# Idle-time matrix products of TensorE ahead of the MLP: 24 products of 128 columns become 9 of 256 or 384

## The diff under test

`keep_busy` gets a width. The two groups of 9 products of 128 columns become 3 products of 384 columns each; the group of 2 becomes 1 of 256; the group of 4 becomes 2 of 256. The columns of each group stay the same (1152, 1152, 256 and 512). In instructions as the trace counts them, 48 matmuls and 48 weight loads become 18 and 18, so 60 fewer stand ahead of the later code of TensorE. The fillers behind the MLP, which call the helper with its default width, stay as they are.

```diff
-            def keep_busy(products, b, at=0):
-
-
-                zeros = nc.const_aps.tensor(0.0, [128, 128], F32)
+            def keep_busy(products, b, at=0, wide=1):
+
+                zeros = nc.const_aps.tensor(0.0, [128, 128 * wide], F32)
                 for _ in range(products):
-                    nc.tensor.matmul(bank[b][0:32, at:at + 128], zeros[:, 0:32], zeros, start=True, stop=True)
-
-            keep_busy(9, 4)
+                    nc.tensor.matmul(bank[b][0:32, at:at + 128 * wide], zeros[:, 0:32], zeros, start=True, stop=True)
+
+            keep_busy(3, 4, wide=3)
             pe.wait_ge(S["mean_made"], 1)
...
                 project(j)
-            keep_busy(9, 4)
+            keep_busy(3, 4, wide=3)
             scores(0)
...
-            keep_busy(2, PROB[2])
+            keep_busy(1, PROB[2], wide=2)
             project_out(0)
...
-                keep_busy((0, 4)[j], SCORE[3])
+                keep_busy((0, 2)[j], SCORE[3], wide=2)
             pe.wait_ge(S["m1_fold"], 1)
```

## The computation

```python
def reference(x, ...):              # x is (16, 96, 16, 16), float32
    x = window_attention_block(x)   # RMS norm, shifted 8x8 windows, 8 heads, residual; RMS norm, MLP with gelu, residual
    x = depthwise_conv(x)           # 3x3, weights rounded to powers of two, fixed-point input
    x = gate(x)                     # sigmoid(logits of pooled mean, max, min + x)
    return nnmf_block(x)            # below; then layer norm, MLP with gelu, residual

def nnmf_conv(x, w):                # 6 groups, 3x3
    h = full(1 / cout)
    for _ in range(25):
        recon = conv2d(h, wt, HEADS)
        h = h * conv2d(x / maximum(recon, EPS), wp, HEADS)
        h = h / maximum(h.sum(axis=1, keepdims=True), EPS)
    return h
```

## Where the time went without the edit

| | us |
|---|---|
| median of 3 runs | 200.85 (200.81 to 201.27) |
| the profiled execution's own time | 201.3 |
| its span, slowest core (cores 197.9 to 199.5) | 199.5 |
| TensorE matmul busy | 187.1 (94%), 5900 instructions |
| TensorE weight load busy | 160.2 (80%), 5900 instructions |
| VectorE busy | 146.0 (73%) |
| ScalarE busy | 102.4 (51%) |
| GpSimd busy | 11.1 (6%) |
| all fillers, L921 to the image banks | 7.2, 42 instructions, mean 335 ns |

### Its profile

How to read it: one execution, slowest core, us unless ns; L and a number is a source line. 1 busy time by engine, 2 the same in 40 slices (tenths; PEclk the granted TensorE clock), 3 DMA queues, 4 the chain that set the end, 5 groups by cost and what they waited for, 6 DMA issues and landing times.

```text
span 199.5 us, 12932 instructions; the slowest of 8 cores (197.9 to 199.5 us)
## 1 busy us (share of the span) xinstructions
PE 187.1 (94%) x5900; PEld 160.2 (80%) x5900; DVE 146.0 (73%) x614; ACT 102.4 (51%) x365; POOL 11.1 (6%) x23
## 2 busy tenths in 40 slices
PE   8999999999889999999999999999999999999994
PEld 6748579668778888988888889888888898888762
DVE  2799888675767777787777777877777778777552
ACT  2686674473345445445454454454544544555182
POOL 5350700000000000000000000000000000000000
PEclk9999999999999999999999999999999999999999
DMA  2791000000000000000000000000000000000001
GB/s 75 122 283 45 5 0 0 5 3 3 3 3 2 0 0 0 0 0 0 3 0 0 0 0 0 0 0 2 0 0 0 2 0 0 2 0 0 7 0 39
DMA packets 1489, 3.01 MB, mean 15 GB/s; under 512 B 288, under 2 KB 800, under 8 KB 1472
## 3 DMA queue, kind: packets, MB, share of 16 engines
q1 hardware_dynamic: 1360, 2.69, 5.7%
q10 hardware_dynamic: 112, 0.11, 0.2%
HBM read 2.60 MB, written 0.20 MB: 14 GB/s over the span
## 4 chain that ended last, share of the span: by engine, by line
PE 75%; ACT 14%; DVE 6%; issue 3%; DVEq 0%
PE image L1101 26%; PE image L1082 21%; PE sums L1116 9%; ACT ry L516 4%; ACT image L514 4%; PE image L921 3%; DVE hf L857 3%; ACT sums L522 3%; PE image L1131 3%; ACT sums L520 2%; PE image L1278 1%; PE image L967 1%; PE image L1053 1%; PE image L959 1%; PE sums L959 1%
## 5 line engine op out<-in xcount | busy, mean ns | idle before, releaser
L1082 PE MATMUL image<-hf,band 64*64 64x64 f32 x2352 | 61.2, 221 | 7.1 <-DVE hf L857 6.1
L1082 PEld LDWEIGHTS image<-hf,band 64*64 64x64 f32 x2352 | 52.2, 134 | 12.7 <-DVE hf L857 9.4
L1101 PE MATMUL image<-nf,band 64*64 64x64 f32 x2400 | 58.0, 221 | 0.2
L1101 PEld LDWEIGHTS image<-nf,band 64*64 64x64 f32 x2400 | 52.3, 134 | 2.2 <-issue 0.5
L514 ACT ACTIVATE image<-image 128x162 f32<-128x162 f32 (+1 forms) x96 | 24.6, 257 | 43.0 <-PE image L1082 40.3
L831 DVE SCALAR_TENSOR_TENSOR rt<-image,ry 128x162 f32<-128x162 f32 (+1 forms) x96 | 27.1, 282 | 19.2 <-ACT ry L516 17.9
L1116 PE MATMUL sums<-hf,con 128*64 128x64 f32 x600 | 32.0, 234 | 0.1
L850 DVE SCALAR_TENSOR_TENSOR hf<-image,hf 128x128 f32<-128x128 f32 (+1 forms) x100 | 25.4, 254 | 8.3 <-PE image L1101 7.2
L857 DVE SCALAR_TENSOR_TENSOR hf<-sums,hf 128x128 f32<-128x128 f32 (+1 forms) x100 | 25.3, 254 | 6.1 <-ACT sums L522 5.4
L1116 PEld LDWEIGHTS sums<-hf,con 128*64 128x64 f32 x600 | 23.6, 136 | 5.8 <-DVE hf L850 0.3
L843 DVE SCALAR_TENSOR_TENSOR nf<-rt,ru 128x162 f32<-128x162 f32 (+1 forms) x96 | 27.0, 281 | 1.7
(11 more groups left out here) (190 smaller groups left out, 159.1 us busy)
## 6 DMA issues: line engine op xcount, KB each, us to landing
band<-in_band SPq DMA_DIRECT2D x1, 768.0 KB, 9.5
con<-in_con SPq DMA_DIRECT2D x1, 504.0 KB, 6.9
w<-in_w SPq DMA_DIRECT2D x1, 336.0 KB, 10.5
w<-in_w SPq DMA_DIRECT2D x1, 288.0 KB, 9.1
xw<-in_xw SPq DMA_DIRECT2D x1, 192.0 KB, 3.3
x<-in_x SPq DMA_DIRECT2D x1, 192.0 KB, 10.5
out<-out_t SPq DMA_DIRECT2D x2, 96.0 KB, 1.8
wqkv<-in_wqkv ACTq DMA_DIRECT2D x1, 108.0 KB, 3.5
```

What stands on the lines that cost most here:

```text
L1082: mm = nc.tensor.matmul(outer(out, dy, dx), band[rows, 1, c, n], square(hf[rows, j, c]), start=(n == 0), stop=(n == len(NEAR) - 1), skip_g ...
L1101: mm = nc.tensor.matmul(square(out), band[rows, 0, q, n], outer(nf[rows, j, q], dy, dx), start=(n == 0), stop=(n == len(NEAR) - 1), skip_g ...
```

## Expected

The prediction took TensorE as the bound, busy for 94% of the span. Filler time of -0.2 us and instruction fetch of 0 took 200.85 us to 200.65, range 199.9 to 201.2.

## Timing with the edit

New time over old: 0.9973, so close to no change.

The changed kernel takes 200.50 us, median of 22 runs (200.12 to 201.38), beside 201.06 us for the kernel before in as many runs (200.63 to 201.95): ratio 0.9973, 95% interval 0.9963 to 0.9983. A second comparison, made later, gave 200.47 us beside 201.19 us, ratio 0.9966 (0.9955 to 0.9978). So it is faster by 0.27 to 0.34%, some 0.6 us.

The account below looks back on a forecast made before the run.

Parts of the forecast that it names:

- both terms of the sum: Filler products ahead of and in the attention, -0.2 us, and fetching of TensorE's instructions in the loop's first pass, 0.
- the term that was put at 0: TensorE's instruction stalls in the loop's first pass move and do not go: 0, with some tenths to either side.
- Filler time: Wide fillers at the start: second group 1.9 us for 2.12, scores 0.2 us earlier, first group keeps 0.1; total -0.2 us.
- The second step: Later waits in the attention swallow part of what the shorter filler groups save, leaving -0.2 us.
- Instruction fetch: First pass through the loop: block ends move about 30 matmuls on, stalls of 0.32 and 0.74 us move, not go: 0.
- The forecast's rival: A block end covered by slack in attention or gate reaches code with none: 0.7 us more, 201.4 us; slower given 0.15.

## Review

### Why the prediction came out as it did

The time forecast was 200.65 us for a kernel before at 200.85, a gain of 0.2 us, with 199.9 to 201.2 as the range. Measured was 200.50 us, inside the range, with a gain of 0.56 us in one comparison and 0.72 in the other. The sign was right and so was the range; both terms of the sum were wrong. That the sum came near is in part luck: the gain came from the term that was put at 0, and the range held it because that term had been given some tenths to either side.

The main cause of the measured gain: TensorE can work off the first pass through the factorisation's code (384 matmuls) faster than its instructions arrive, block by block, and it stalls for less in all when the block ends fall 30 matmuls further on in the code. With 30 matmuls put back ahead of it and the other fillers wide as in the changed kernel, the time was 1.0005 of the kernel before (0.9988 to 1.0022): the gain was gone. With 128 matmuls more than the changed kernel, a whole block, the first pass was short again (10.88 us). In one profiled execution of each kernel the first pass went from 11.73 to 11.09 us on the mean of 8 cores, and all other parts of the span together moved by 0.12 us. That pair overstates it. Over three executions with the ends as before (24 cores) the mean is 11.51 us, over two of the changed kernel (16 cores) 11.17: 0.34 us less, with a standard error of 0.12.

*Filler time, forecast -0.2 us.* It gave 0.06. The step that failed is the cost of a wide product. It was worked out from 256-column products of other operands (215 ns), which gave 312 ns for 384 columns; measured were 2.06/6 = 343 ns. Against the 118 ns of 128 columns that is nearly in proportion to the columns, so wider products save hardly any time for the same columns. The first group was forecast 0.15 us shorter and took 4.02 us both times. The second step, that later waits swallow part of what a shorter group saves, was right: with the second group made 0.40 us shorter, the second scores waited for keys that GpSimd makes, and 0.12 us was left there.

*Instruction fetch, forecast 0: "the stalls to move and not to go".* They moved to the place forecast, 30 matmuls further, and there were three block ends in the first pass before and after. The step that failed is that a stall is as long wherever it lands. On core 3 the records of the instruction queue (start and duration of a 16,384-byte packet, us) stand beside the first matmuls of the blocks:

```
kernel before, core 3                     changed kernel, core 3
44.47 1.41  -> matmul 594 at 47.40        44.66 1.03  -> matmul 594 at 47.26 (no wait)
48.56 1.19  -> matmul 721 at 51.25        48.20 1.30  -> matmul 721 at 50.88
52.90 0.90  -> matmul 849 at 55.25        51.96 1.03  -> matmul 849 at 54.33
```

From the first matmul of a block it is 0.9 to 1.7 us to the fetch of the next (51.25 to 52.90), the fetch takes 0.9 to 1.4 us, and 1.3 to 1.6 us after its end the first matmul of the new block starts (53.80 to 55.25). Together that is 3.4 to 4.0 us here. TensorE stalls for whatever the work of the block doesn't fill. So the stall is the block's arrival less its work, and the work differs with the place: 12 sum products take 0.65 us, 54 ns each, and the correlations and reconstructions 16 to 25 ns (0.51/32 and 1.15/46). Between the second and third end lie 12 sum products before and 21 after, and the work of that block goes from 3.06 to 3.37 us (9 times 31 ns, 0.28 us, is an estimate of it from 54 less 23). Over the same three and two executions:

| | ends as before | changed kernel |
|---|---|---|
| step at the first block end | 0.08 | 0.05 |
| at the second | 0.28 | 0.30 |
| at the third | 0.60 | 0.30 |
| from the second end to the third | 3.64 | 3.65 |

The block between the second and third end takes as long to arrive in both; it holds 0.3 us more work, and the stall behind it is 0.3 us shorter. This one end has nearly the whole difference. In the single pair of executions it had 0.43 of 0.59 us.

*Is it the place or the count?* The forecast's rival, that a moved block end could cost another stall, names the right mechanism with the other sign. A third reading, that every instruction less saves fetch time, fits the changed kernel alone. It fell in two runs. With 128 matmuls more than the changed kernel, one whole block, the first pass took 10.88 us, although the fillers themselves made that kernel slower (ratio 1.0028, with 1.06 us more in the fillers). With 30 matmuls more than the kernel before, the time was 1.0000 of it (0.9989 to 1.0011), with 0.56 us of step at a new place and 0.55 at the last.

The Trainium skill, page "Runtime: NRT & Kernel Launch", section "Instruction fetch mechanics", says that the sequencer fetches blocks of 16 KiB, 256 instructions, and gets the next while it executes the current one. The trace agrees: packets of 16,384 bytes, and ends 127 or 128 matmuls with as many weight loads apart. The same section of the Trainium skill calls the cost of a crossing mostly hidden. Here the measurement decides, with 0.3 to 1.0 us at single ends of the first pass, and nothing in the later passes.

What stays open: the size. The stalls explain 0.34 us of the mean core (0.12 standard error) and the second group 0.06; the time of the slowest core fell by 0.56 and 0.72, and the span on the mean of all cores and runs by 0.53 in the second comparison. Single executions of the first pass with the ends in the same places gave 11.73, 11.26 and 11.54 us, and the changed kernel's 11.09 and 11.24. Why the fetch starts later on some cores (0.9 to 1.7 us) was not tried. The step between the second and third end was compared by the code that lies there; no run changed the speed of that code alone.

### What to carry to other kernels

Where a stretch of new code runs faster than its instructions arrive (here 256 in about 3.7 us), look for waits on nothing at regular distances in the instruction count, and ask of each block how much work it holds: here 0.3 us more work in the block ahead of the last stall cost nothing, since that stall was 0.3 us shorter. A change of some tens of instructions anywhere ahead (60 here) can move the time by a few tenths of a microsecond through this alone, so put the count back before the change itself is credited or blamed.

### What the runs showed of the hardware that was not expected

- Small filler products have a floor: with 15, 20 or 30 columns (68, 50 and 34 matmuls) their starts lie 32 ns apart. 64 of 36 columns took 36 ns each (2.31 us), while 18 of 128 columns took 118 ns each.
- The packet of the next block can start before the matmuls of the one before it have begun: 41.91 us beside 43.55, in the run with 110 matmuls more than the changed kernel. The block that starts at 43.55 holds 128 quick matmuls. At its end TensorE showed the step of 0.31 us that every kernel has there and no stall beyond it, where 1 to 1.5 us were expected.
- The loop's 216 matmuls with their weight loads, more than one block, ran 23 times with no stall at a block end behind the first pass. In the changed kernel core 3 fetched nothing on this queue between 60.39 and 183.62 us. In the run with 110 matmuls more, every core fetched one block in the midst of the loop (at 72.55 to 151.81 us), and the rest of the loop took 126.06 us all the same.
- A 384-column filler took 4.02/6 = 670 ns in the first 4.8 us and 343 ns in the second group. The profile prints a granted clock of 1.00, the level of 2.4 GHz, for those first 4.8 us, but the clock's first record begins later (at 5.38 us on core 3 of the kernel before; core 6 of the changed kernel has none), so it does not say what was granted there. No run here shows why the fillers were slow.
